# Giving the first six slots of a software-pipelined graph network kernel programs of their own

## The diff under test

Slots 0 to 5 no longer run `emit` with stages left out, but a function `fill` on each compute engine, with an order of its own; from slot 6 on every engine runs `emit` as before. The first x is loaded right after adj, before the vector a and the first weight. The dot products of W1 with a, which VectorE did ahead of the first edge layer, come behind the first edge layer. W1's lower part is computed on VectorE in four pieces (setup_dots); the lower parts of the other four weights stay on GpSimd, in four instructions of 128x512, two ahead of and two behind the inverse deviation of layer 0. In slots 3 to 5 the product z2 is written to a score bank, which is idle until slot 6, instead of rot[1], and the next slot's y1 waits only for r1. The orders differ from those of `emit`: TensorE has layer 2's first product and the edge product ahead of z1, and GpSimd has x_lo behind the sums of layer 1.

```diff
-def slots(eng, emit):
-    for s in range(WARM):
+def slots(eng, emit, fill):
+    for s in range(L_QK):
+        fill(Slot(s - s % BUFS, s % BUFS))
+    for s in range(L_QK, WARM):
         emit(Slot(s - s % BUFS, s % BUFS))
             sp.dma_start(adj_sb[:, :], adj).then_inc(adj_in, 16)
+            load(0, 0)
             sp.dma_start(a_rows, l1_a.rearrange("(t n) o -> o t n", t=2).to_broadcast([P, 2, FEATS]),
                          allow_slow_non_contiguous=True).then_inc(a_in, 16)
             load_weight(0)
-            load(0, 0)
+            load(1, 1)
-            for n in range(1, -L_LOAD):
-                load(n, n % 4)
-                if n == 1:
-                    load_weight(1)
+            load_weight(1)
+            load(2, 2)
-            def split_weight(n):
+            def split_weight(n, chunks):
                 pool.wait_ge(w_hi_done, n + 1)
-                pool.tensor_tensor(weights[w_order[n]][1][:, :, :], stage[n % 2],
-                                  weights[w_order[n]][0][:, :, :].bitcast(F32), ALU.subtract)\
-                   .then_inc(w_lo_done, 1)
+                for k in chunks:
+                    ins = pool.tensor_tensor(weights[w_order[n]][1][:, k, :], stage[n % 2][:, k, :],
+                                             weights[w_order[n]][0][:, k, :].bitcast(F32), ALU.subtract)
+                if k == KC - 1:
+                    ins.then_inc(w_lo_done, 1)
+            def fill(slot):
+                if slot.first(L_GCN):
+                    pool.wait_ge(const_in, 16 * 6)
+                if slot.on(L_GCN):
+                    slot.wait(pool, x2_done, L_GCN)
+                    slot.wait(pool, r2_done, L_GCN, 1)
+                    pool.tensor_tensor(x2b[:, :], x2[:, slot.buf(L_GCN, 2), :], bias2[:, :], ALU.add)\
+                        .then_inc(x2b_done, 1)
+                for n in range(1, len(w_order)):
                     if slot.first(n):
-                        split_weight(n)
-            pool.wait_ge(const_in, 16 * 6)
+                        split_weight(n, (0, 1))
+                inv_std(slot, "0", L_EDGE)
+                for n in range(1, len(w_order)):
+                    if slot.first(n):
+                        split_weight(n, (2, 3))
+                if slot.on(L_GAT):
+                    b2 = slot.buf(L_GAT, 2)
+                    slot.wait(pool, e1_done, L_GAT)
+                    pool.tensor_scalar(e1[:, :], e1[:, :], 1.0, -1.0, ALU.min, ALU.add)\
+                        .then_inc(e1m_done, 1)
+                    slot.wait(pool, e1m_done, L_GAT)
+                    slot.wait(pool, r1_done, L_GAT)
+                    pool.tensor_tensor(r1[:, b2, :], r1[:, b2, :], e1[:, :], ALU.add)\
+                        .then_inc(r1_sum_done, 1)
+                low_x(Slot(slot.base, slot.offset + 1))
+                if slot.on(L_GCN):
+                    inv_std(slot, "2", L_GCN)
+                if slot.on(L_GAT):
+                    inv_std(slot, "1", L_GAT)
+                if slot.on(L_V):
+                    slot.wait(pool, x3_done, L_V)
+                    pool.tensor_tensor(x4[:, slot.buf(L_V, BUFS), :], x3[:, slot.buf(L_V, 2), :],
+                                       bv_row[:, :], ALU.add).then_inc(x4_init, 1)
             low_x(Slot(0, 0))
-            slots(pool, emit)
+            slots(pool, emit, fill)
+            def fill(slot):
+                b2, b4 = slot.buf(L_ATT, 2), slot.buf(L_ATT, 4)
+                if slot.first(L_ATT):
+                    act.wait_ge(setup_mm, 2)
...
+                round_x(Slot(slot.base, slot.offset + 1))
...
+                if slot.on(L_TR):
+                    buf = slot.buf(L_TR, BUFS)
+                    slot.wait(act, xt_mm, L_TR)
+                    act.activation(xt_hi[:, :, buf, :], rot[2][:, :].rearrange("p (k n) -> p k n", k=KC),
+                                   ACT.Copy).then_inc(xt_hi_done, 1)
...
+            def setup_dots():
+                dve.wait_ge(a_in, 16)
+                dve.wait_ge(w_in[0], 16)
+                for k in range(KC):
+                    for n in range(2):
+                        if k > 0:
+                            dve.wait_ge(wa_done, 2 * k + n - 1)
+                        dve.tensor_tensor_reduce(out=wa_tmp[:, n, :], in0=stage[0][:, k, :],
+                                                 in1=a_rows[:, n, :], scale=1.0, scalar=0.0,
+                                                 op0=ALU.mult, op1=ALU.add,
+                                                 accum_out=wa_col[:, n * KC + k:n * KC + k + 1])\
+                           .then_inc(wa_done, 1)
+                dve.wait_ge(w_hi_done, 1)
+                for k in range(KC):
+                    ins = dve.tensor_tensor(weights["w1"][1][:, k, :], stage[0][:, k, :],
+                                            weights["w1"][0][:, k, :].bitcast(F32), ALU.subtract)
+                ins.then_inc(w_lo_done, 1)
+                dve.wait_ge(adj_in, 16)
+                dve.tensor_scalar(mask[:, :], adj_sb[:, :], 0.0, MASKED, ALU.is_equal, ALU.mult)\
+                   .then_inc(consts_done, 1)
+                dve.tensor_scalar(beta_i[:, :], ident[:, :], beta_col[:, 0:1], None, ALU.mult)\
+                   .then_inc(consts_done, 1)
+                dve.wait_ge(setup_mm, 2)
+                dve.tensor_copy(u1[:, :], rot[1][:, :]).then_inc(setup_copied, 1)
+                dve.wait_ge(setup_copied, 2)
+                dve.wait_ge(u2_done, 1)
+            def fill(slot):
+                e2, e4 = slot.buf(L_EDGE, 2), slot.buf(L_EDGE, 4)
+                a2, a4 = slot.buf(L_ATT, 2), slot.buf(L_ATT, 4)
+                g2, g4 = slot.buf(L_GAT, 2), slot.buf(L_GAT, 4)
+                c2 = slot.buf(L_GCN, 2)
+                if slot.on(L_GCN):
+                    slot.wait(dve, rs_done["1"], L_GCN)
+                    slot.wait(dve, x2b_done, L_GCN, 2)
+                    slot.wait(dve, y2_mm, L_GCN, 2)
+                    dve.tensor_scalar(x2[:, c2, :], r1[:, c2, :], mv["1"][:, c2, 0:1], rs["1"][:, c2, 0:1],
+                                      ALU.subtract, ALU.mult).then_inc(x2_done, 1)
...
+                slot.wait(dve, edge_mm, L_EDGE)
+                dve.tensor_reduce(edge_max[:, :], rot[0][:, :], axis=AX.X, op=ALU.max)\
+                    .then_inc(edge_max_done, 1)
...
+                if slot.first(L_EDGE):
+                    setup_dots()
...
+                if slot.on(L_GCN):
+                    slot.wait(dve, z2_mm, L_GCN)
+                    slot.wait(dve, x2b_done, L_GCN)
+                    slot.wait(dve, x3_done, L_GCN, 1)
+                    dve.tensor_tensor(r2[:, :], score_bank[0][:, :], x2b[:, :], ALU.add).then_inc(r2_done, 1)
+                    slot.wait(dve, r2_done, L_GCN)
+                    statistics("2", r2[:, :])
+                if slot.on(L_GAT):
+                    slot.wait(dve, r1_sum_done, L_GAT)
+                    statistics("1", r1[:, g2, :])
+                if slot.on(L_GCN):
+                    slot.wait(dve, st_done["2"], L_GCN)
+                    aggregate("2", c2)
+                if slot.on(L_GAT):
+                    slot.wait(dve, st_done["1"], L_GAT)
+                    aggregate("1", g2)
+                dot_products(slot)
+            slots(dve, emit, fill)
+            def fill(slot):
+                g2, g4 = slot.buf(L_GAT, 2), slot.buf(L_GAT, 4)
+                if slot.on(L_GAT):
+                    slot.wait(pe, att_t_done, L_GAT)
+                    if slot.first(L_GAT):
+                        pe.wait_ge(setup_copied, 2)
+                        pe.wait_ge(u2_done, 1)
+                    slot.wait(pe, r1_done, L_GAT, 1)
+                    for k in range(KC):
+                        ins = pe.matmul(rot[1][:, k * P:(k + 1) * P], x1[:, g4, k * P:(k + 1) * P],
+                                        att_t[:, g2, :], start=True, stop=True)
+                    ins.then_inc(y1_mm, 1)
+                if slot.on(L_ATT):
+                    b4 = slot.buf(L_ATT, 4)
+                    slot.wait(pe, dots_done, L_ATT)
+                    slot.wait(pe, z0_done, L_ATT, 1)
+                    pe.transpose(s2_bank[:, 0:P], s2_col[:, b4:b4 + 1].to_broadcast([P, P]), ident[:, :])\
+                      .then_inc(s2_mm, 1)
+                if slot.on(L_GCN):
+                    slot.wait(pe, x2_done, L_GCN)
+                    slot.wait_last(pe, (xt_lo_done, L_TR, 1), (y2_lo_done, L_GCN, 1))
+                    for k in range(KC):
+                        ins = pe.matmul(rot[2][:, k * P:(k + 1) * P], x2[:, slot.buf(L_GCN, 2), k * P:(k + 1) * P],
+                                        adj_t[:, :], start=True, stop=True)
+                    ins.then_inc(y2_mm, 1)
+                slot.wait(pe, x_lo_done, L_EDGE)
+                slot.wait(pe, edge_max_done, L_EDGE, 1)
+                three(rot[0][:, :], (adj_t_hi[:, :], adj_t_lo[:, :]), (x_hi[:, :], x_lo[:, :]), True, True)\
+                    .then_inc(edge_mm, 1)
```

(197 more changed lines are left out.)

8 lines of the change are left out of this document (removed).

## What the kernel has to compute

```python
# layer 0 (adj is 128x128)
A = einsum('od,bdn->bon', adj, x); C = einsum('od,bdn->bon', adj, x) + b[None, :, None]
pre = A[:, :, None, :] + (C - A)[:, :, :, None]
x = layernorm(x + max(relu(pre), axis=-1))
# layer 1
h = x @ W; s1 = h @ a1; s2 = h @ a2
e = leaky_relu(s1[:, :, None] + s2[:, None, :], 0.2) * adj[None]
x = layernorm(x + elu(softmax(e, axis=2) @ h + beta * h))
# layer 2
x = layernorm(x + (adj @ x) @ weight + bias)
# layer 3, 8 heads of 64
q, k, v = x @ Wq + bq, x @ Wk + bk, x @ Wv + bv
scores = q @ k^T / 8 + (adj == 0 ? -1e9 : 0)
x = layernorm(x + softmax(scores) @ v)
```

## The kernel as it stood

| what | value |
|---|---|
| median of 3 runs | 2746.07 us (2745.15 to 2746.2) |
| the profiled execution | 2746.01 us, span 2744.2 us, mean granted TensorE clock 0.993 |
| TensorE matmuls (PE) | 2677.5 us busy, 98% of the span |
| VectorE (DVE) | 1925.9 us, 70% |
| ScalarE (ACT) | 1474.4 us, 54% |
| GpSimd (POOL) | 1483.6 us, 54% |
| weight loads (PEld) | 2404.0 us, 88%, they overlap PE |
| share of PE in the chain that ended last | 96% |

### Profiler output for the unedited kernel

How to read it: one execution, slowest core, us unless ns; L and a number is a source line. 1 busy time by engine, 2 the same in 40 slices (tenths; PEclk the granted TensorE clock), 3 DMA queues, 4 the chain that set the end, 5 groups by cost and what they waited for, 6 DMA issues and landing times.

```text
span 2744.2 us, 60531 instructions
## 1 busy us (share of the span) xinstructions
PE 2677.5 (98%) x19593; PEld 2404.0 (88%) x19593; DVE 1925.9 (70%) x6165; ACT 1474.4 (54%) x4360; POOL 1483.6 (54%) x1806
## 2 busy tenths in 40 slices
PE   4899999999999999999999999999999999999996
PEld 3799899889889889989988988988998998898896
DVE  7777776776777776777767767767777777767753
ACT  3355555555555555555555555555555555555554
POOL 5655555555555555555555555555556555555541
PEclk9999999999999999999999999999999999999998
DMA  4000000000000000000000000000000000000000
GB/s 124 15 22 28 28 24 27 27 24 27 24 27 27 19 29 30 20 27 31 19 27 31 20 27 31 20 27 31 20 27 27 24 27 27 24 27 27 13 16 24
DMA packets 41607, 75.19 MB, mean 27 GB/s; under 512 B 5584, under 2 KB 5712, under 8 KB 41424
## 3 DMA queue, kind: packets, MB, share of 16 engines
q1 hardware_dynamic: 41424, 73.49, 8.3%
HBM read 39.92 MB, written 33.55 MB: 27 GB/s over the span
## 4 chain that ended last, share of the span: by engine, by line
PE 96%; DVE 1%; issue 1%; ACT 1%; DMA 0%; POOL 0%; ACTq 0%; SPq 0%; POOLq 0%; DVEq 0%
PE rot L796 24%; PE rot L798 23%; PE rot L797 23%; PE score L917 5%; PE rot L904 5%; PE rot L853 4%; PE rot L889 4%; PE rot L939 2%; PE rot L952 2%; PE rot L873 2%; PE rot L877 2%; PE s_bank L861 0%; PE att_bank L945 0%; DMA probs<-in_L_gnn_W 0%; DVE x L644 0%
## 5 line engine op out<-in xcount | busy, mean ns | idle before, releaser
L338 POOL TENSOR_TENSOR ve<-mv,eps_col 128x1 f32<-128x1 f32 (+1 forms) x448 | 88.1, 197 | 695.5 <-ACT e L503 352.8
L796 PE MATMUL rot<-w_hi,y_hi 128*128 128x512 f32 x1024 | 425.2, 415 | 5.6 <-DVE y_lo L634 4.7
L360 POOL TENSOR_TENSOR x2b<-x,bias 128x512 f32<-128x512 f32 x128 | 203.5, 1590 | 416.4 <-DVE x L644 416.4
L798 PE MATMUL rot<-w_hi,y_lo 128*128 128x512 f32 x1024 | 404.8, 395 | 0.0
L797 PE MATMUL rot<-w_lo,y_hi 128*128 128x512 f32 x1024 | 404.2, 395 | 0.0
L549 ACT ACTIVATE probs<-score,sc_nmax 128x128 f32<-128x128 f32 x1024 | 357.0, 371 | 11.4 <-DVE sc_nmax L757 11.4
L796 PE MATMUL rot<-xt_hi,wk_hi 128*128 128x256 f32 x1024 | 299.8, 293 | 0.0
L634 DVE TENSOR_TENSOR y_lo<-rot,y_hi 128x512 fp32r<-128x512 f32 x128 | 88.5, 691 | 296.4 <-ACT y_hi L467 296.4
L798 PE MATMUL rot<-xt_hi,wk_lo 128*128 128x256 f32 x1024 | 290.2, 283 | 0.0
L798 PE MATMUL rot<-xt_hi,wq_lo 128*128 128x256 f32 x1024 | 289.8, 283 | 0.0
L797 PE MATMUL rot<-xt_lo,wq_hi 128*128 128x256 f32 x1024 | 289.7, 283 | 0.0
(11 more groups left out here) (117 smaller groups left out, 7758.5 us busy)
## 6 DMA issues: line engine op xcount, KB each, us to landing
x_in<-in_x SPq DMA_DIRECT2D x128, 256.0 KB, 2.6
out_x<-x SPq DMA_DIRECT2D x128, 256.0 KB, 2.2
probs<-in_L_gnn_W SPq DMA_DIRECT2D x1, 1024.0 KB, 8.0
v_sb<-in_L_gnn_weight SPq DMA_DIRECT2D x1, 1024.0 KB, 7.1
probs<-in_L_gnn_Wv SPq DMA_DIRECT2D x1, 1024.0 KB, 5.4
v_sb<-in_L_gnn_Wq SPq DMA_DIRECT2D x1, 1024.0 KB, 5.3
probs<-in_L_gnn_Wk SPq DMA_DIRECT2D x1, 1024.0 KB, 5.4
x<-in_L_gnn_a SPq DMA_DIRECT2D x1, 512.0 KB, 5.7
```

The costliest lines, as they stand in the source:

```text
L360: pool.tensor_tensor(x2b[:, :], x2[:, slot.buf(L_GCN, 2), :], bias2[:, :], ALU.add)\
L796: pe.matmul(outp, lh, rh, start=first, stop=False)
L798: return pe.matmul(outp, ll, rh, start=False, stop=last)
```

## A guess before measuring

TensorE sets the pace from 100 us; before that, the fill's path runs through VectorE, stretched by GpSimd. Gains of 9, 3 and 6 us make 18, less 4 for GpSimd's limit: 14 us gained, 2732 us predicted, between 2723 and 2740.

## Measured

The edit hardly moved the run time (-0.28%).

The kernel takes 2738.55 us (median of 8 runs, 2737.11 to 2739.21) where the kernel before takes 2746.08 us (8 runs, 2745.15 to 2747.29): 7.5 us less, ratio 0.9972, 95% interval 0.9961 to 0.9982. That is 0.28% less, with the whole interval on the faster side (0.18 to 0.39%), inside the range of 2723 to 2740, and about half of the 14 us forecast.

A forecast was written before the change was run, and what follows sets the result against it.

The forecast's parts named there:

- All of the effect lies ahead of steady work: From 100 us TensorE is busy without a gap and unchanged, so the whole effect lies in the first 100 us.
- The start hardly moves: First 15 us, 13.7 us of TensorE idle: first attention scores still need the first weight, its eight dot products and copies.
- VectorE gets W1's lower part on top: In the start, VectorE also computes W1's lower part in that same stretch; no separate size given.
- Three stretched x2 give back about 9 us: Three slots have x2 beside a weight's subtraction, 12 us in all; quarter pieces with x2 ahead return about 9 us.
- Five stretched dot products give back 3 us: Five slots lose 1.1 us in the dot product; the new place of x_lo returns perhaps 3 of 5.5 us.
- z2 in a bank of its own gives 6 us or more: TensorE's 3.0 us wait for rot[1] ahead of y1, in two or three slots, is removed: 6 us or more.
- GpSimd becomes the limit at about 14 us a slot: In the fill, GpSimd's own work in a slot becomes the next limit at about 14 us; 4 us taken off.
- the deduction: 4 us taken off the 18 us of summed gains because GpSimd's own work becomes the next limit, leaving 14 us.

## Looking back

### Why the prediction had the side right and nearly twice the gain

The forecast was 14 us less, all of it in the first 100 us; 7.5 us were measured (8.4 in the span of the trace). The main cause of what was measured: slots 1 to 5 became 13.2 us shorter, as GpSimd's weight subtractions no longer hold layer 2's input x2 (three times) and the first attention operation of slot 1 on VectorE, and layer 2's product z2 has a bank of its own; and a wait for small constants at the very start, new on VectorE's path, is the largest part of 4.9 us that the start gives back.

- **All of the effect lies ahead of steady work: right.** The first Q projection of slot 6 came 8.34 us earlier (99.81 to 91.47 us) and the span is 8.4 us shorter. TensorE is busy in every window from 100 to 2500 us, in both.
- **The start hardly moves: wrong, and this is the step that failed.** It was argued from the landing of the first weight, W1, alone. The change also put VectorE's wait for all six constants (the last landed at about 13.1 us) ahead of the eight dot products of W1, which need none of them. They began at 13.79 instead of 9.75 us, and the first attention scores at 26.70 instead of 21.82. With the dot products put ahead of that wait, the kernel took 2734.5 us; with the order kept and the one 0.5 KB constant that is needed loaded early, 2735.5 us. In the traces slot 6 starts 3.1 and 2.5 us earlier for it, in the times it is 4.2 and 3.2 us. The other 1.8 us or so of the 4.9 are not the wait: with the dot products ahead of it they still began 0.9 us later than before the change (10.63 against 9.75), and what follows them, now with W1's lower part in it, took 0.9 us longer.
- **VectorE gets W1's lower part on top: right as a cost (2.49 us), wrong as a suspect.** Moved back to GpSimd, ahead of slot 1, it made the kernel slower (2.6 us in the times, 5.0 in the start of slot 6), since GpSimd's pieces then stand beside the dot products, of which seven take 1.75 us instead of 0.69.
- **Three stretched x2 give back about 9 us: right in size, and the place of x2 does it, not the pieces.** x2 is layer 2's input, an operation of 128x512 on VectorE. The forecast counted 12 us lost beside three subtractions and expected 9 back from two means together, x2 ahead of GpSimd's work and the subtractions in pieces. Before, x2 took 4.77, 4.07 and 3.14 us beside a subtraction of 4.6 us; after, 0.55 us each time, which is 10.3 us of VectorE's time, so no more than that was lost. With each weight in one instruction again, x2 stayed at 0.55 us and the kernel lost only 2.2 us (2.0 in the trace). What frees x2 is that GpSimd first has to wait for x2 itself. What held it was GpSimd's subtraction, which began first (48.19 against 48.26 us) and ended 0.3 us before x2 did. With the subtraction in one instruction, a 128x128 operation with two SBUF operands took 3.93 us beside one of 4.61 us, and statistics with one operand took 0.69 us beside the same one. The Trainium skill, in "SBUF — State Buffer", section "Who interferes with whom", gives the ports that VectorE shares with GpSimd as the reason: an instruction of VectorE with two SBUF inputs contends with one of GpSimd that reads SBUF, a tensor_scalar such as x2 can contend too, by the mode that it runs in, and whichever was issued first keeps the shared ports for its whole length. The traces agree with these durations; they do not show in which mode x2 ran.
- **Five stretched dot products give back 3 us: about right.** The one of slot 1 is still 1.76 us, those of slots 0, 2, 3 and 4 are 0.68 or 0.69; the first of the pair became 0.91 in slots 3 and 4. That is 1.06 + 1.06 + 0.87 + 0.87 = 3.9 us of VectorE's time; the part of slot 0 (1.06) lies ahead of slot 1.
- **z2 in a bank of its own gives 6 us or more: mechanism right, size too large.** With z2 back in the bank that layer 1 uses, the kernel is 3.5 us slower in the times, 4.6 in the start of slot 6. The wait of TensorE that was counted, 3.0 us ahead of layer 1's first product y1, stands in two slots (3.01 and 3.19 us) and was not worth its length; by the trace, what counts is that z2 no longer stands 1.0 to 1.5 us for layer 1's sum r1.
- **GpSimd becomes the limit at about 14 us a slot: right, though not alone.** Slots 3 and 4 are 14.06 and 15.00 us, and GpSimd is busy for 28.05 of the 30 us from 45 to 75 us. With 2.5 us more work on GpSimd slots 3 and 4 grew by 2.5 us each, slot 2 by 3.6, and the kernel took 2746.1 us, no better than before the change. But z2 back in the shared bank, with no more work on GpSimd, made the same two slots 1.6 and 1.7 us longer.
- **A term that the forecast left out: W1's subtraction beside the first attention operation.** Before, this subtraction of 4.96 us on GpSimd held the operation for 3.54 us in slot 1. It now takes 0.29 us, and slot 1 fell by 3.26 us, from 11.49 to 8.23. With W1's lower part on GpSimd again, but ahead of slot 1, slot 1 stayed at 8.24 us.
- **The sum of the slots:** forecast 14 us after the deduction, measured 13.2. That the two are so close is luck: 3.3 us stand in slot 1, for the most part in an operation that was not counted, and the bank gave less than counted. The single term that spoiled the total is the start, put at nothing and measured at 4.9 us.

Not settled: how the 13.2 us divide among the orders. Two parts were taken out by themselves: the bank (4.6 us in the trace) and the pieces (0.9 us in slots 1 to 5, and 1.05 ahead of them). The 3.3 us of slot 1 are read from the traces as said above. The remaining 4.4 us or so are put down to the places of x2, the edge layer and x_lo by the traces only; no run tried one of these alone.

### What to carry to other kernels

When work is moved in an engine that runs in order, list the waits that it now stands behind, not only the work: eight dot products that were ready at 10.4 us stood for 3.4 us behind a wait for constants that they do not read. Give a constant that the first step needs a load and a semaphore of its own. When one engine holds another, first try to put the held instruction ahead of what starts the holder; cutting the holder in pieces then adds little (about 2 us here), and the next limit is largely the holder's own row of work.

### What the runs showed of the hardware that was not expected

With W1's lower part back on GpSimd in four pieces, VectorE and GpSimd took strict turns while GpSimd's instructions followed one another without a gap: dot products of 0.69 us ran at one every 1.67 us, and pieces of 1.25 us at one every 1.68 us. So pieces do let VectorE in at each boundary (a dot product took 1.75 us where, with each weight in one instruction, it took 4.27), but a row of them slowed both engines.
